# Transformer block on one core: the last tile's attention and base layer reordered

**Trace summary.** The page is one execution under the profiler, slowest core; times in us unless marked ns, Lnnn a source line. Parts: engine busy times, 40 slices in busy tenths (PEclk is TensorE's granted clock), DMA queues, the critical chain, the costliest instruction groups (busy, mean ns, idle before and its releaser), DMA issues.

```text
span 1289.4 us, 30624 instructions
## 1 busy us (share of the span) xinstructions
PE 1246.4 (97%) x12324; PEld 644.3 (50%) x12324; DVE 1066.9 (83%) x1486; ACT 749.4 (58%) x1158; POOL 418.5 (32%) x336
## 2 busy tenths in 40 slices
PE   6898799999999999999999999999999999999998
PEld 4554344545555544555554555545455555554544
DVE  5799788888888888888888888898888888888884
ACT  4876456655556665555666655556665555665531
POOL 0122242344334333432333344323334432433320
PEclk9999899999999999999999999999999999999999
DMA  9824433444433334444333444333344443333230
GB/s 368 286 67 100 113 85 80 100 114 114 91 88 99 94 90 107 114 98 98 92 98 84 101 114 112 90 88 101 82 100 112 114 98 85 97 97 71 75 83 33
DMA packets 295444, 136.36 MB, mean 106 GB/s; under 512 B 265072, under 2 KB 266096, under 8 KB 295408
## 3 DMA queue, kind: packets, MB, share of 16 engines
q1 hardware_dynamic: 228688, 112.28, 33.0%
q10 hardware_dynamic: 66720, 23.60, 7.7%
HBM read 86.03 MB, written 33.03 MB: 92 GB/s over the span
## 4 chain that ended last, share of the span: by engine, by line
PE 82%; DVE 7%; DMA 3%; issue 3%; ACT 2%; POOL 1%; SPq 0%; DVEq 0%; ACTq 0%; POOLq 0%
PE acc L1543 22%; PE acc L1552 22%; PE dense_acc L1702 22%; PE attn_ps L1645 6%; PE dense_acc L1712 2%; DMA turn_dram<-x_turned 2%; DMA work<-wT_dram 2%; PE low_ps L1681 1%; PE low_ps L1674 1%; PE low_ps L1675 1%; PE dense_acc L1717 1%; PE dense_acc L1725 1%; ACT work L397 1%; PE dense_acc L1574 1%; DVE work L1291 1%
## 5 line engine op out<-in xcount | busy, mean ns | idle before, releaser
L1702 PE MATMUL dense_acc<-base_parts,x 128*128 128x512 f16 x1488 | 332.2, 381 | 0.0
L397 ACT COPY work<-work 32x512 f16<-32x512 f16 x508 | 312.7, 616 | 12.6 <-PE attn_ps L1645 0.5
L1702 PEld LDWEIGHTS dense_acc<-base_parts,x 128*128 128x128 f16 x1488 | 146.4, 100 | 165.2 <-issue 2.7
L610 POOL TENSOR_TENSOR work<-work 128x1024 f16<-128x1024 f32 x32 | 68.4, 2139 | 234.2 <-ACT work L874 234.2
L1134 DVE SCALAR_TENSOR_TENSOR work<-acc,acc_to_a,biases_sb 128x512 f32<-128x512 f32 x192 | 136.3, 738 | 2.1 <-PE acc L1552 0.2
L577 POOL TENSOR_TENSOR columns<-columns 128x1 f32<-128x1 f32 x31 | 8.9, 288 | 384.7 <-ACT work L766 384.7
L734 ACT CAST x_hi<-x_turned 128x1024 f16<-128x1024 f32 x31 | 32.4, 1044 | 160.9 <-PE acc L1552 160.9
L1543 PE MATMUL acc<-w_hi_q,x_hi 128*128 128x512 f16 x496 | 117.2, 379 | 2.7 <-DVE work L1134 2.7
L1543 PE MATMUL acc<-w_hi_k,x_hi 128*128 128x512 f16 x496 | 117.5, 380 | 1.0 <-issue 1.0
L1543 PE MATMUL acc<-v_parts,x_hi 128*128 128x512 f16 x496 | 118.1, 381 | 0.0
L1552 PE MATMUL acc<-w_hi_k,x_lo 128*128 128x512 f16 x496 | 117.2, 379 | 0.0
(11 more groups left out here) (210 smaller groups left out, 2064.6 us busy)
## 6 DMA issues: line engine op xcount, KB each, us to landing
work<-x_dram SPq DMA_DIRECT2D x64, 512.0 KB, 3.6
work<-work SPq DMA_DIRECT2D x256, 64.0 KB, 2.0
work<-x_dram SPq DMA_DIRECT2D x124, 128.0 KB, 3.7
out_dram<-work SPq DMA_DIRECT2D x31, 512.0 KB, 2.6
x_turned<-turn_dram ACTq DMA_DIRECT2D x30, 512.0 KB, 3.3
work<-wT_dram SPq DMA_DIRECT2D x16, 512.0 KB, 9.6
turn_dram<-x_turned SPq DMA_DIRECT2D x64, 128.0 KB, 3.4
turn_dram<-x_turned ACTq DMA_DIRECT2D x60, 128.0 KB, 4.4
```

The lines of the kernel that those rows point to most:

```text
L397: copy(diag[c * QD:(c + 1) * QD, :, c, j::NQ, :], src).then_inc(vdiag_ready, 1)
L610: nc.gpsimd.tensor_tensor(v_parts_t[:, :, 1, :], turned3, v_parts_t[:, :, 0, :], ALU.subtract).then_inc(v_lo_ready, 1)
L1702: nc.tensor.matmul(dense_acc[n][:, :], rows_part[:, k, :], w_part[:, k, cols], start=(k == 0 and m == 0), stop=False)
```

**Old kernel.**

| | before |
|---|---|
| median of 3 runs | 1291.38 us (1290.38 to 1291.48) |
| profiled execution, time / span | 1291.18 / 1289.4 us |
| granted clock of TensorE, mean | 0.994 |
| TensorE busy | 1246.4 us (97%) |
| VectorE busy | 1066.9 us (83%) |
| ScalarE busy | 749.4 us (58%) |
| GpSimd busy | 418.5 us (32%) |
| share of the chain that ended last | PE 82%, DVE 7%, DMA 3%, issue 3% |

**Reference program.**

```python
# x: 2 x 2048 x 1024 float32, 32 heads of 32
def attn(h):                      # attention over the 32 heads within one row
    q = (h @ wq.T + bq).reshape(B, S, H, D)      # k and v likewise
    scores = einsum('bshd,bstd->bsht', q, k) / sqrt(D)
    return einsum('bsht,bstd->bshd', softmax(scores), v).reshape(B, S, E)

def ffn(h):                       # 8 experts of rank 16, the best 2 of each row
    weights, selected = top_k(h @ gate_w.T, 2); weights = softmax(weights)
    w_full = sum(one_hot(selected, 8) * weights[..., None], axis=2)
    low = einsum('bsd,erd->ebsr', h, lora_A)
    return h @ base_w.T + base_b + 2.0 * einsum('ebsr,eor,bse->bso', low, lora_B, w_full)

x = x + attn(layernorm(x))
x = x + ffn(layernorm(x))
```

**Modification.** In step 31, VectorE takes 6 of the 16 copies of v and ScalarE keeps 10, three of them ahead of the exponentials. TensorE does the context of tile 31 after 11 of the 16 chunks of tile 30's base layer, and the other five, the turn of the low-rank rows and a filler of 8 products after it; VectorE's `low_low` of tile 30 moves into the tail. GpSimd adds the base bias of tile 30 in step 30, in place in `x1`; tile 31's rows then live in `xfin`. In the tail the filler is 2 products and not 20, the last rows are turned and cast in two halves of four chunks, and the base layer of tile 31 is done half by half of its columns, each with its own low-rank terms.

```diff
         def attended(p):
-            return xfin if isinstance(p, int) and p == 0 else x1
+            return xfin if isinstance(p, int) and p in (0, T - 1) else x1
+        def biased_home(p):
+            return x1 if isinstance(p, int) and p == T - 2 else xfin
-        def spread_v(copy, c):
-            for j in range(NQ):
+        def spread_v(copy, c, quads=range(NQ)):
+            for j in quads:
 ...
# sync: stores
-                sp.dma_start(rows(out, p), xfin).then_inc(y_stored, 16)
+                sp.dma_start(rows(out, p), biased_home(p)).then_inc(y_stored, 16)
-                sp.dma_start(rows(out, T - 1)[:, s], x1[:, s]).then_inc(y_stored, 16)
+                sp.dma_start(rows(out, T - 1)[:, s], xfin[:, s]).then_inc(y_stored, 16)
 ...
# gpsimd: base_bias and step
-                h = attended(p)
-                biased = h if isinstance(p, int) and p in (0, T - 1) else xfin
+                h, biased = attended(p), biased_home(p)
-                elif biased is xfin:
+                elif h is not biased:
                     pool.wait_ge(y_stored, 16 * (p + 1))
             def step(t):
                 x2_low(t - 1)
-                base_bias(t - 1)
+                if tile(t, 1):
+                    base_bias(t - 1)
 ...
                     second_lo(t + 1)
+                    if not tile(t, 2):
+                        base_bias(t)
                     v_low(t + 1)
 ...
# scalar: x2_high(T - 1)
-                    act.wait_ge(turned2, 1)
-                    nc.scalar.copy(x2_hi, rows_ps).then_inc(x2hi_ready, 1)
+                    for h in range(2):
+                        k = slice(h * KC // 2, (h + 1) * KC // 2)
+                        act.wait_ge(turned2, h + 1)
+                        nc.scalar.copy(x2_hi[:, k, :], rows_ps[:, k, :]).then_inc(x2hi_ready, 1)
 ...
+            def last_step(t):
+                x2_high(t - 1)
+                act.wait_ge(v_lo_ready, t + 1)
+                act.wait_ge(scored, t + 1)
+                spread_v(nc.scalar.copy, 0, range(NQ - 1))
+                exponentials(t)
+                spread_v(nc.scalar.copy, 0, range(NQ - 1, NQ))
+                spread_v(nc.scalar.copy, 1)
+                spread_v(nc.scalar.copy, 2, range(NQ // 2))
+                probabilities_high(t)
+                gate_exp(t - 1)
+                low_copy(t - 1)
 ...
# vector
             def x2_low(p):
-                dve.wait_ge(x2hi_ready, p + 1)
+                dve.wait_ge(x2hi_ready, p + 2)
 ...
             def finish(p, n):
-                h = x1 if isinstance(p, int) and p == T - 1 else xfin
+                h = biased_home(p)
 ...
             def last_step(t):
-                gate_top(t - 1)
+                dve.wait_ge(v_lo_ready, t + 1)
+                spread_v(nc.vector.tensor_copy, 3)
                 sum_exponentials(t)
                 probabilities(t)
+                gate_top(t - 1)
+                spread_v(nc.vector.tensor_copy, 2, range(NQ // 2, NQ))
+                probabilities_low(t)
                 gate_rest(t - 1)
-                probabilities_low(t)
-                low_low(t - 1)
             def tail(t):
                 turn_context(t - 1)
                 attention_end(t - 1)
                 stats2(t - 1)
+                low_low(t - 2)
                 norm2(t - 1)
 ...
# tensor
-            def turn_rows(src, done):
+            def turn_rows(src, done, last_of=(KC - 1,)):
                 for k in range(KC):
                     mm = nc.tensor.transpose(rows_ps[:, k, :], src[:, k * P:(k + 1) * P], ident[:, :])
-                mm.then_inc(done, 1)
+                    if k in last_of:
+                        mm.then_inc(done, 1)
 ...
+            def lora_half(p, n):
+                pe.wait_ge(low_hi_ready, p + 1)
+                pe.wait_ge(lowt_ready, p + 2)
+                cols = slice(n * HALF, (n + 1) * HALF)
+                for low_part, up_part in ((0, 0), (0, 1), (1, 0)):
+                    mm = nc.tensor.matmul(dense_acc[n][:, :], low_parts[:, low_part, :], lora_parts[:, up_part, cols],
+                                          start=False, stop=(low_part == 1))
+                mm.then_inc(base_acc, 1)
 ...
# tensor: step(t), the last step
                 if not tile(t, 1):
                     experts(t - 1)
-                    dense_all(t - 1)
+                    pe.wait_ge(base_free, 2 * t - 1)
+                    dense(0, 0, KC)
+                    pe.wait_ge(base_free, 2 * t)
+                    dense(1, 0, 3)
                     context(t)
+                    dense(1, 3, 5)
+                    turn_low(t - 1)
+                    dense(1, 5, KC)
+                    pe.wait_ge(b_biased, 2 * t + 2)
+                    keep_busy(KC)
                     dense_lora(t - 1)
                     return
 ...
             def tail(t):
-                pe.wait_ge(b_biased, 2 * t)
-                keep_busy(2 * KC)
                 turn2(t - 1)
-                keep_busy(KC // 2)
-                pe.wait_ge(x2hi_ready, t)
-                for n in range(NB):
-                    pe.wait_ge(base_free, 2 * t - 1 + n)
-                    dense_terms(n, 0, 2, True)
+                keep_busy(2)
+                pe.wait_ge(base_free, 2 * t - 1)
+                for h in range(2):
+                    pe.wait_ge(x2hi_ready, t + h)
+                    for rows_part, w_part in parts_of[0:2]:
+                        for k in range(h * KC // 2, (h + 1) * KC // 2):
+                            nc.tensor.matmul(dense_acc[0][:, :], rows_part[:, k, :], w_part[:, k, 0:HALF],
+                                             start=(k == 0 and w_part is w_hi["base"]), stop=False)
                 experts(t - 1)
-                for n in range(NB):
-                    dense_terms(n, 2, 3, False)
+                dense_terms(0, 2, 3, False)
+                pe.wait_ge(base_free, 2 * t)
+                dense_terms(1, 0, 1, True)
                 turn_low(t - 1)
-                dense_lora(t - 1)
+                dense_terms(1, 1, 2, False)
+                lora_half(t - 1, 0)
+                dense_terms(1, 2, 3, False)
+                lora_half(t - 1, 1)
```

More of the change, by code:

```diff
@@ L891, in spread @@
                     spread_v(nc.scalar.copy, c)
+            def last_step(t):
[10 more added lines that the diff above has]
+                low_copy(t - 1)
             def step(t):
+                if not tile(t, 1):
+                    return last_step(t)
                 x2_high(t - 1)
@@ L896, in step @@
                 exponentials(t)
-                if not tile(t, 1):
-                    gate_exp(t - 1)
                 spread(t, (1, 2))
@@ L901, in step @@
                 spread(t, (3,))
-                if not tile(t, 1):
-                    low_copy(t - 1)
-                    return
                 k_high(t + 1)
@@ L1264, in attention_end @@
                     dve.wait_ge(x2_turned, 1)
+                if attended(p) is xfin and p > 0:
+                    dve.wait_ge(y_stored, 16 * p)
                 nc.vector.scalar_tensor_tensor(out=attended(p), in0=turned, scalar=ctx_undo[:, 0:1], in1=res, op0=ALU.mult,
@@ L1664, in turn2 @@
                 pe.wait_ge(xn2_ready, p + 1)
-                turn_rows(x2_rows_in(p), turned2)
+                turn_rows(x2_rows_in(p), turned2, (KC // 2 - 1, KC - 1))
             def experts_high(p):
```

**After the run.** New time over old: 0.9954, so close to no change.

| | before | after |
|---|---|---|
| median | 1291.48 us (1290.38 to 1292.78) | 1284.72 us |
| ratio after / before | | 0.9954, 95% interval 0.9941 to 0.9967 |
| profiled execution, time / span | 1291.18 / 1289.4 us | 1286.07 / 1284.2 us |
| granted clock of TensorE, mean | 0.994 | 0.996 |
| TensorE busy | 1246.4 us | 1243.0 us |

The kernel became 0.46% faster: 5.9 us by the ratio, with an interval of 4.3 to 7.6 us. One further execution of the changed kernel, of 2425.71 us at a granted clock of 0.822, stands apart from the other four and is not part of the ratio.

The account below looks back on a forecast made before the run. The last 45 us were taken as bound by TensorE's stream and the short VectorE and ScalarE operations it waits for; gains of 3.0 + 1.0 + 0.4 + 0.6 = 5.0 us gave 1286.5 us, range 1285.0 to 1289.0.

Parts of the forecast that it names:

- the bias addition moved forward removes nothing from the chain: Under turning the last rows: tile 30's earlier bias addition gains nothing, since it falls into idle GpSimd time.
- VectorE's gate work of tile 30: Behind the last context: this VectorE work delays the following transpose by about 0.2 us, leaving 3.0 of 3.2 us.
- The first piece: Last context product, tile 31: starts near 1258.0 us instead of 1261.25, 3.2 us earlier, of which 3.0 us remain.
- The other shortfall named: Step 30: the early bias addition might slow the transposed rows of the tile in front; called small, no size given.
- Turning in halves: Tail, last rows: first transpose to first base product falls from 2.20 to about 1.2 us, 1.0 us off.
- The final stream: Tail, tile 31's base layer: covered low-rank cast gives 0.4 us, one finish less behind the last product 0.6 us.
- the allowance for shared store time: End of the final stream: the saved 0.7 us finish is counted as 0.6, a little less for shared store time.
- The way to no gain: Final 13 us stream: thin TensorE work halves its clock for half of it, adding 6.5 us, giving 1293; held unlikely.

**Why the prediction held, and where a step of it failed.**

The forecast was 1286.5 us, from gains of 5.0 us, in a range of 1285.0 to 1289.0. The median is 1284.72 us, 0.3 us under the range's lower end. The ratio of 0.9954 is 5.9 us with an interval of 4.3 to 7.6, and in the traces the stretch from the last scores to the end shrank from 43.54 to 38.41 us, by 5.13. So direction, place and size of the gain were forecast, and the range left too little room below. One condition of the gain was taken for worthless, and there the forecast was lucky.

**Main cause.** TensorE starts the context product of the last tile after 33 of tile 30's base products and not after all 48, with the copies of v and the split probabilities ready by then: 12.22 us behind the tile's scores and not 15.39. That is 3.17 of the 5.13 us, and it was forecast at 3.0. The rest is 0.78 us from turning the last rows in halves and 1.18 us from the new order of the final stream. With the context put back behind all base products and nothing else changed, the kernel took 1.0004 of the time before (0.9994 to 1.0013): the whole gain was gone. That is more than this piece, 5.55 us from scores to end. The context then started 0.9 us later than in the kernel before, 0.49 of it a wait for VectorE's gate chain of tile 30; and TensorE next waited 2.67 us for `low_low` in its new place in the tail, after which a lower clock cost another 1.5 us. The earlier start has three conditions, each of which the runs show to be needed:

- TensorE's order: putting it back costs the 5.55 us.
- The copies of v shared with VectorE: with all sixteen on ScalarE, TensorE waits 2.49 us for the last of them, and the end comes 3.64 us later.
- The bias addition of the tile in front moved out of the way: with it back in step 31, the end comes 3.19 us later (one execution).

These three costs add up to far more than the gain, as each alone undoes all of this piece: from the last scores to the first transpose the three runs take 24.50, 24.08 and 23.66 us, against 20.46 for the changed kernel and 23.63 for the kernel before.

**The step that failed: "the bias addition moved forward removes nothing from the chain, since it falls into idle GpSimd time".** It looked at GpSimd alone, whose time is indeed free there, and not at what the addition does to VectorE: run beside VectorE's new float16 copies, it holds them up. With the addition back in step 31, a copy that began beside it took 2.33 us instead of 0.29 and ended 0.15 us after the addition did. That the total came out is luck in this step: the change moves the addition, so the four copies take 1.30 us, which is what the sum had silently assumed at 0.29 each. What moving the addition alone would do to the kernel before, which has no copy of v on VectorE in that stretch, was not run. The trace of before already showed the effect:

```profile
1233.88 2.12 POOL L604 TENSOR_TENSOR work<-work 128x1024 f16<-128x1024 f32 x1
1234.02 2.54 DVE L1095 TENSOR_SCALAR work<-work,mv,columns 128x1024 f32<-128x1024 f32 x1 [0.73 <-POOL columns L594]
...
1250.51 2.36 POOL L624 TENSOR_TENSOR work<-work,biases_sb 128x1024 f32<-128x1024 f32 x1 [0.36 <-DMA out_dram<-work]
...
1251.58 1.22 DVE L1335 TENSOR_REDUCE top<-work 128x32 f32<-128x1024 f32 x1
...
1268.62 0.81 DVE L1095 TENSOR_SCALAR work<-work,mv,columns 128x1024 f32<-128x1024 f32 x1 [0.73 <-POOL columns L594]
```

The normalisation of tile 30's rows ran from 1234.02 beside a subtraction of GpSimd that had begun at 1233.88, and took 2.54 us; the same operation on tile 31's rows, with GpSimd idle, took 0.81 us at 1268.62, which is also the median of its 33 executions. And it showed that not every operation is hit: VectorE's sum of exponentials at 1251.58 took 1.22 us beside the very same bias addition (1250.51 to 1252.87), as it did in the changed kernel at 1251.22 without it. The Trainium skill, page "SBUF — State Buffer", section "Who interferes with whom", states that VectorE's copies and tensor_scalar operations in a two-port mode and GpSimd's operations exclude each other for a whole instruction, and that tensor_reduce never contends on this chip. The traces agree in the times of all three kinds: copy 0.29 against 2.33 us, tensor_scalar 0.81 against 2.54, reduction 1.22 in both. In which mode VectorE ran these operations no trace here shows.

**VectorE's gate work of tile 30, forecast to delay the transpose behind the context by 0.2 us.** It did not. VectorE ended that work at 1259.64 by the profile, and the transpose started at 1259.58, right behind the context. From the context's start to the first transpose of the last rows are 8.24 us in both kernels, and `low_low`, newly among VectorE's operations there (0.28 us at 1264.56), falls into its wait for GpSimd's root of the variance. The first piece is therefore 3.2 and not 3.0. The other shortfall named, the early bias addition slowing tile 30's rows, did not come either: VectorE's transpose of them took 1.25 us in both kernels.

**Turning in halves, forecast 1.0 us.** It gave 0.78 (2.20 to 1.42), and turning in one piece alone costs 0.87 (one execution). The term was too large by 0.2: the cast of the first half starts 0.69 us after the first transpose (1266.25 to 1266.94), takes 0.54 (half of 1.07), and the first product starts 0.19 later. The two filler products are not what holds it back: without any filler the interval is 1.42 us too, and that run's profile puts the product's wait of 0.33 us down to the cast.

**The final stream, forecast 0.4 + 0.6 us.** The 0.4 stood for a covered cast of the low-rank rows, the 0.6 for one finish less behind the last product. They gave 1.18. With the base layer in the old order (one execution) the last finishes start 0.39 us later and the end comes a further 0.75 us later, one whole finish; the allowance for shared store time was not needed.

**The way to no gain, a halved clock in the final stream.** It did not come. The change kept TensorE's idle time before the last transposes at 0.24 us by the profile. Taking all ten filler products out as well left idle stretches of 1.04 and 0.74 us, transposes of 1.09 us and a ratio of 0.9961 (0.9947 to 0.9975). The mechanism itself is real: in the three runs where TensorE stood idle for 2.15 us (bias back in step 31), 2.49 us (all copies on ScalarE) and 2.67 us (context put back), the granted clock went to 0.53 to 0.68 (the lower level, 1.2 GHz, for most of the stretch) right after, and what followed took longer: the context 2.74 us instead of 1.52, the transposes 1.97 instead of 1.09. It cost 1.2 to 1.5 us each time, not 6.5, as the clock was back at 1.00 within about 5 us.

**Why the median fell more than the trace.** In eight profiled executions of kernels with nearly the same work ahead of that point, the last scores began between 1244.04 and 1247.60 us. The profiled execution of the changed kernel took 1286.07 us, three others 1284.42 to 1284.72. The 1.35 to 1.65 us between them are within that variation; where in those executions they lie was not traced.

**What to carry to other kernels.**

An engine that nobody waits for is not therefore free: before giving VectorE a copy or a cast, look at what GpSimd does at that very time, and move that first. In a tail where several engines feed one start, undoing the parts one by one shows which are conditions of each other; here three costs of 3.2 to 5.6 us stand for one gain of 3.2. And measure a change at the end of a long kernel from an anchor just ahead of it, since the stretch before varied by 3.6 us here, more than half the gain.

**What the runs showed of the hardware.**

- VectorE's copy of 32x512 float16 took 0.29 us alone and 2.33 us when it began beside a GpSimd addition of 128x1024 float32; it ended 0.15 us after it. Two copies that began 0.38 and 0.21 us before the end of a GpSimd subtraction took 0.52 and 0.35 us and ended 0.14 us after it. The copy that began 0.10 us ahead of the addition took its 0.29 us. VectorE was the one that waited: GpSimd's 2.40 us are nearly those it takes elsewhere (2.36).
- The same copy is 0.29 us on VectorE and 0.64 us on ScalarE.
- An idle stretch of TensorE can cost more than its own length: with 2.49 us of idle time, 2.42 us of later context became 3.62 us at the first transpose, as the granted clock was 0.53 for the next 2.7 us and 0.78 for 2.0 us more. Idle stretches of 1.87 us (kernel before) and 1.04 us (no filler) were followed by no such fall.
